# Attention: key stacking issued from ScalarE's queue, and maximum tiles from unit 6

## What was changed

The twelve transfers that stack the keys of the next step leave SyncE's queue. ScalarE issues them, two after the exponential of each of units 0 to 5; those of the first two steps are issued ahead of the loop. SyncE still issues the twelve of the queries. The 64 maximum tiles are spread over units 6 to 30 in place of 8 to 30; the first still waits for all 24 transfers.

```diff
-                for e in range(8, UNITS - 1):
+                for e in range(6, UNITS - 1):
                     places += [e] * (2 if e % 2 == 0 else 5 if (e // 2 - 1) % KEY_TILES >= POOLED else 4)
...
-                for which, target, parts in ((0, queries, (qk_hi, qk_lo, qk_hi)), (1, keys, (qk_hi, qk_hi, qk_lo))):
-                    sp.wait_ge(qk_split, 4 * n + 2 * which + 2)
-                    for row, part in enumerate(parts):
-                        for j in range(G_HEADS):
-                            sp.dma_start(target[row * HEAD:(row + 1) * HEAD, buffer, j, :],
-                                         part[j * HEAD:(j + 1) * HEAD, buffer, which, :]).then_inc(stacked[buffer], 16)
+                sp.wait_ge(qk_split, 4 * n + 2)
+                for row, part in enumerate((qk_hi, qk_lo, qk_hi)):
+                    for j in range(G_HEADS):
+                        sp.dma_start(queries[row * HEAD:(row + 1) * HEAD, buffer, j, :],
+                                     part[j * HEAD:(j + 1) * HEAD, buffer, 0, :]).then_inc(stacked[buffer], 16)
...
-            for i, tile_before in enumerate(before_all[:-1]):
+            def stack_key(n, buffer, place):
+
+                row, j = place // G_HEADS, place % G_HEADS
+                part = (qk_hi, qk_hi, qk_lo)[row]
+                act.wait_ge(qk_split, 4 * n + 4)
+                need(act, scored, (n - 1) * UNITS)
+                act.dma_start(keys[row * HEAD:(row + 1) * HEAD, buffer, j, :],
+                              part[j * HEAD:(j + 1) * HEAD, buffer, 1, :]).then_inc(stacked[buffer], 16)
+
+            for i, tile_before in enumerate(before_all[:2 * KT + 4]):
                 aux(*tile_before, (i + 1) % 2)
+            for place in range(3 * G_HEADS):
+                stack_key(0, 0, place)
+            for i, tile_before in enumerate(before_all[2 * KT + 4:-1]):
+                aux(*tile_before, (i + 2 * KT + 5) % 2)
+            for place in range(3 * G_HEADS):
+                stack_key(1, 1, place)
...
                             exp(n, unit)
+                        if 0 <= unit < 6 and not (is_first(b) and g == 0) and not (is_last(b) and g == GROUPS - 1):
+                            for place in (2 * unit, 2 * unit + 1):
+                                stack_key(n + 1, (g + 1) % 2, place)
```

## What the kernel has to compute

```python
q = _split(lora_linear(x, Wq, bq, Bq, Aq))
k = _split(lora_linear(x, Wk, bk, Bk, Ak))
v = _split(lora_linear(x, Wv, bv, Bv, Av))
scores = jnp.einsum('bhqd,bhkd->bhqk', q, k) * SCALE
attn = jax.nn.softmax(scores, axis=-1)
out = jnp.einsum('bhqk,bhkd->bhqd', attn, v)
...
x = _layernorm(x + _L1_attn_ref(x, ...), axis=-1)
```

## The kernel as it stood

| | |
|---|---|
| time, median of 3 runs | 3208.34 us (3207.06 to 3225.86) |
| span of the profiled execution | 3204.7 us; a device time of its own is not given beside it |
| TensorE matmul busy | 2773.1 us, 87% of the span |
| VectorE busy | 1794.9 us, 56% |
| ScalarE busy | 1067.9 us, 33% |
| GpSimd busy | 654.4 us, 20% |
| granted TensorE clock, mean | 0.941 of full speed |
| ScalarE, attention exponentials | 556.1 us, 512 of 1112 ns each |
| VectorE, attention maxima | 645.8 us, 1024 of 681 ns each (some 16 us of it ahead of the first step) |

### Its profile

How to read it: one execution, slowest core, us unless ns; L and a number is a source line. 1 busy time by engine, 2 the same in 40 slices (tenths; PEclk the granted TensorE clock), 3 DMA queues, 4 the chain that set the end, 5 groups by cost and what they waited for, 6 DMA issues and landing times. The chain is left out here.

```text
span 3204.7 us, 37424 instructions
## 1 busy us (share of the span) xinstructions
PE 2773.1 (87%) x13555; PEld 1268.8 (40%) x13555; DVE 1794.9 (56%) x2682; ACT 1067.9 (33%) x1345; POOL 654.4 (20%) x363
## 2 busy tenths in 40 slices
PE   7999812999999678889989988888998886999998
PEld 6888711555555331222222223222232112444443
DVE  3655577544456445677667674677746653334434
ACT  2222211222222022555335552355525452222222
POOL 0000043000000001334324352233524352000000
PEclk9999956999999677999999999999999898999999
DMA  3112124010012220101001010010101002010010
GB/s 118 53 66 79 40 105 164 15 41 27 26 44 76 76 66 1 47 21 47 21 27 47 21 47 22 27 49 19 47 21 47 21 27 80 27 53 27 26 53 27
DMA packets 80736, 147.84 MB, mean 46 GB/s; under 512 B 15681, under 2 KB 15809, under 8 KB 80193
## 3 DMA queue, kind: packets, MB, share of 16 engines
q1 hardware_dynamic: 78560, 141.22, 14.0%
q10 hardware_dynamic: 2016, 4.52, 0.4%
HBM read 82.40 MB, written 37.88 MB: 38 GB/s over the span
## 5 line engine op out<-in xcount | busy, mean ns | idle before, releaser
L1517 ACT ACTIVATE att_probs<-att_score_ps,att_exp_scale 128x1024 f32<-128x1024 f32 x512 | 556.1, 1112 | 590.2 <-PE att_score_ps L1777 528.9
L1616 DVE TENSOR_REDUCE att_maxes<-att_aux_ps 128x1 f32<-128x512 f32 x1024 | 645.8, 681 | 182.0 <-PE att_aux_ps L1751 179.8
L1751 PE MATMUL att_aux_ps<-att_keys,att_queries 96*128 96x512 f16 x1024 | 377.5, 400 | 127.0 <-DVE att_maxes L1616 100.6
L1433 POOL TENSOR_TENSOR att_prob_sums<-att_probs 128x1024 f32<-128x1024 f32 x64 | 154.2, 2421 | 908.1 <-ACT att_probs L1517 908.1
L1777 PE MATMUL att_score_ps<-att_queries,att_keys 98*128 98x512 f16 x1024 | 311.4, 391 | 23.7 <-ACT att_probs L1517 18.2
L1438 POOL TENSOR_TENSOR att_prob_sums<-att_prob_sums,att_probs 128x1024 f32<-128x1024 f32 x128 | 307.5, 2426 | 31.1 <-ACT att_probs L1517 31.0
L1751 PEld LDWEIGHTS att_aux_ps<-att_keys,att_queries 96*128 96x128 f16 x1024 | 86.6, 97 | 554.0 <-DVE att_maxes L1616 504.5
L1792 PE MATMUL att_mix_ps<-att_probs,att_v 128*32 128x512 f32 x2048 | 280.1, 619 | 0.0
L836 POOL TENSOR_TENSOR ffn_var_eps<-ffn_moments,ffn_eps 128x4 f32<-128x4 f32 x16 | 3.2, 201 | 1007.0 <-DVE ffn_moments L940 1007.0
L973 DVE TENSOR_TENSOR ffn_hidden<-ffn_up_ps,ffn_gated 128x512 f32<-128x512 f32 x88 | 60.7, 690 | 258.9 <-ACT ffn_gated L869 258.9
L976 DVE SCALAR_TENSOR_TENSOR ffn_hidden<-ffn_up_ps,up_scale,ffn_gated 128x512 f32<-128x512 f32 x96 | 71.9, 749 | 231.9 <-ACT ffn_gated L869 231.3
(11 more groups left out here) (188 smaller groups left out, 5011.1 us busy)
## 6 DMA issues: line engine op xcount, KB each, us to landing
ffn_x_tok<-after_stage SPq DMA_DIRECT2D x16, 1024.0 KB, 8.0
att_x_tok<-after_stage SPq DMA_DIRECT2D x16, 1024.0 KB, 6.7
ternary_raw<-in_L_ffn_w SPq DMA_DIRECT2D x3, 2816.0 KB, 18.2
ret_x_t<-in_L_attn_x_T SPq DMA_DIRECT2D x8, 1024.0 KB, 7.1
ret_x_tok<-in_L_attn_x SPq DMA_DIRECT2D x8, 1024.0 KB, 5.2
after_stage<-ret_total SPq DMA_DIRECT2D x8, 1024.0 KB, 5.0
after_stage<-ffn_total SPq DMA_DIRECT2D x8, 1024.0 KB, 5.3
att_queries<-att_qk_hi SPq DMA_DIRECT2D x128, 64.0 KB, 2.0
```

Source lines behind the costliest of these rows:

```text
L1433: nc.gpsimd.tensor_tensor(sums, probs[:, (unit - 2) % PROBS], probs[:, unit % PROBS], ALU.add).then_inc(pooled, 1)
L1517: nc.scalar.activation(probs[:, unit % PROBS], score_ps[:, unit % 2], ACT.Exp, scale=exp_scale[:, 0:1]).then_inc(exp_made, 1)
L1616: nc.vector.tensor_reduce(maxes[:, t // HALVES, t % HALVES:t % HALVES + 1], aux_ps[:, bank], AX.X, ALU.max).then_inc(maxed, 1)
L1751: last = nc.tensor.matmul(aux_ps[:, bank], queries[0:3 * HEAD, buffer, j, qt * P:(qt + 1) * P], keys[0:3 * HEAD, buffer, j, kh * CHUNK:(kh ...
```

## On the chip

New time over old: 1.0132, so slower.

The changed kernel takes 3256.78 us, median of 4 runs (3254.47 to 3258.06), against 3209.11 us of the kernel before (4 runs): a ratio of 1.0132, 95% interval 1.010 to 1.0163, slower by about 42 us by the ratio and 48 us by the medians and by the spans of the two profiles (3204.7 and 3252.7 us). One of the four executions of the kernel before took 3225.86 us, the other three 3207.06 to 3209.88.

A forecast was written before the change was run, and what follows sets the result against it. The prediction took TensorE to set the pace inside attention. Stalls of 2 to 5 us in eleven steps, less 1 us gained in 15 steps, made about +24 us: 3232 us, range 3195 to 3275.

The forecast's parts named there:

- SyncE's queue is not what holds the step, so emptying it gains nothing: SyncE's twelve issues, about 7.5 us a step: removing them alone was put at nearly nothing, since the first maximum ran without waiting.
- The last pair of key transfers goes out behind the exponential of unit 5 and lands later than unit 6 asks for it: Read group-1 step: last pair issued at 1721.3 or later, landing near 1723.5 at best, 1726 if delayed; TensorE stands in unit 6.
- 2 to 5 us in each of eleven steps of groups 1 to 3: Attention, unit 6: TensorE's stall for late keys was put at 2 to 5 us in each of these eleven steps.
- the sum: Whole kernel: stalls of 2 to 5 us in eleven steps, less 1 us in 15 steps, giving about +24 us.
- Nothing for group 0: Attention, group-0 steps: no stall loss was expected, because their projections come later.
- About 1 us gained in every step from thinner maxima: Attention: about five of 64 maximum tiles move into units 6 and 7, thinning the rest, worth perhaps 1 us a step.
- Issues cost 3.9 to 7.5 us of ScalarE per step, less if they hide under an exponential: ScalarE, units 0 to 5: twelve issues cost 3.9 us at its earlier rate, 7.5 at SyncE's, less if hidden.
- a few microseconds: Prologue ahead of the attention loop: it was expected to lose a few microseconds.
- the gain of 15 us: Attention: the thinner maxima's gain of 1 us in each of 15 steps, taken off the stalls.

## Afterwards

### Why the prediction was right on the way and the range, and short on the size

The forecast was 3232 us, 24 us slower, in a range of 3195 to 3275; measured were 3256.78, 48 us slower by the medians. Attention runs in 16 steps, one for each batch element and group of four heads (groups 0 to 3); a step has 32 units, each with one exponential on ScalarE, and in fifteen steps maximum tiles for the next step.

The largest cause that the runs show is a wait that the two halves of the change make together: the first maximum tile is now asked for in unit 6, while the last key transfer is issued during the exponential of unit 5 and lands 2 us later. TensorE, which works in order, stood for the keys in eight of fifteen steps, 29.6 us in all, and behind each of these waits it worked at half clock: eight equal matmuls took 1.93 or 1.94 us there and 1.06 or 1.07 at full clock. With that wait alone taken away the ratio fell from 1.0132 to 1.0067, half of the loss. The other half stays without the wait, and most of it is the clock too: the profile of that run is 29.1 us longer than that of the kernel before, of which 5.6 are a later start of the loop over the steps and 22.4 are TensorE's busy time in it with an unchanged number of matmuls.

- *SyncE's queue is not what holds the step, so emptying it gains nothing.* Right. With the issues moved and the maxima left at unit 8 the kernel was not faster but slower, ratio 1.0042. The Trainium skill, page "DMA: Bandwidth & Descriptors", section "Issuing engines are not separate DMA queues", says that issuing from several engines saves only the issuing time. The trace agrees: the twelve issues cost 0.55 us each on ScalarE where they had cost 0.59 on SyncE, and landing took the same 2.0 us.
- *The last pair of key transfers goes out behind the exponential of unit 5 and lands later than unit 6 asks for it, and TensorE stands there with unit 7's scores behind it.* Right in mechanism. For the group-1 step that it read, the prediction put the landing 15 to 17 us after the step's first exponential; in the changed kernel the first maximum of that step began after 15.2 us, behind a wait of 3.55.
- *2 to 5 us in each of eleven steps of groups 1 to 3.* The size of a wait was right, 3.0 to 4.3 us, but there were eight: 29.6 us where the sum has 11 x 3.5 = 38.5. In three of the four group-2 steps the first maximum comes at 23 to 24 us, when the keys have just landed. Nor is a wait worth its length: taking it away gave back 11.3 us of idle time and 8.6 us of busy time through the clock. The rest of the 29.6 TensorE then stood for other engines: 20.5 us ahead of scores for exponentials instead of 12.4, 90.1 us ahead of maximum matmuls for VectorE instead of 79.8.
- *Nothing for group 0.* This failed. Its four steps lost 7.6 us together without waiting for keys. With the maxima from unit 6 and all issues left on SyncE the ratio was already 1.0046, and in that profile the later three steps of group 0 took 127 to 133 us against 125 to 127.
- *About 1 us gained in every step from thinner maxima.* This failed. TensorE's idle time ahead of maximum matmuls that ended with VectorE's reduction fell from 100.6 to 93.9 us in the whole program, under half a microsecond a step, and no run with maxima from unit 6 was faster than the kernel before, not even the one that had neither a wait for keys nor issues in the loop (ratio 1.0049).
- *Issues cost 3.9 to 7.5 us of ScalarE per step, less if they hide under an exponential.* They take 12 x 0.546 = 6.6 us, and most of it hides: in the group-1 step that the prediction read, the exponential of unit 5 ended 13.4 us after the first one, 1.3 us later than before. Ahead of the loop nothing hides them, and it starts 4.3 us later; the forecast named "a few microseconds" there, but its sum (38.5 less 15) does not hold them.
- *The term that was missing is the clock.* The sum has no entry for it. In attention TensorE's busy time grew by 31.0 of the 43.2 us with an unchanged number of matmuls, the granted clock falling from 0.97 to 0.94; 8.6 of the 31.0 go with the wait. What half speed costs can be estimated from two executions of the same group-1 step in one profile of the changed kernel: 84.5 us at a clock of 0.90, 80.0 us at 0.96. That is about 17 and 6 us at half speed, so 4.5 us for some 10 us, 0.43 for each microsecond. The Trainium skill, page "TensorE: Matmul & The Clock Gate", section "HAM oscillation — how this bites in real kernels", describes a loop that cools TensorE at every wait for a transfer and counts half of the throttled time as lost; the 0.43 is near that. Whole executions of one kernel give a like price: with maxima from unit 6 and no key transfers in the loop it took 3224.27 us at a mean clock of 0.933 and 3236.87 at 0.928, 12.6 us for some 34 more at half speed. Filling the wait with 3.2 us of useless matmuls kept the clock up in six of seven steps and made the kernel some 13 to 16 us faster, which a wait that cost only its own length could not do.

So the total came out inside the range in part by luck: the waits were put too high and the gain of 15 us did not come, while the clock, at 31.0 us the largest term, was left out.

How the loss divides, from the ratios: 0.65% goes with the wait for keys and the clock behind it. The other 0.67% is what tiles and issues cost without that wait. Each half alone cost 0.46% and 0.42%; a kernel with neither, which kept only the issues ahead of the loop, still showed 0.26% (0.06 to 0.47). What stays open is why the clock falls without a wait for keys. It falls behind the first maximum in none of the seven steps of groups 1 and 3 with maxima from unit 8, and in three to seven of them in the kernels with maxima from unit 6 and nothing filled in, most often where ScalarE also issues; no run held the clock fixed or filled the shorter idle stretches there (1.28 and 1.42 us in one step whose clock fell, 1.27 and 1.42 in one whose clock did not).

### What to carry to other kernels

Before a consumer is moved earlier in an in-order engine, the landing of its last producer is to be compared with the new place: here a transfer issued in unit 5 fed a tile in unit 6, and TensorE stood 29.6 us for it. Issuing earlier is not landing earlier: with all twelve issues behind units 0 to 2 the kernel took 3254.34 us, as long as the change. Two changes that each cost little are to be priced together where one sets the other's wait. An idle stretch of TensorE is to be entered in the sum with the clock that follows it, read from the granted clock and from the durations of equal matmuls behind it; and a kernel whose wait is gone is to be read for the clock once more, since here half of the loss stayed.

### What the runs showed of the hardware that was not expected

- A transfer's issue overlapped the exponential that ScalarE was executing: in one group-1 step of the changed kernel the issue of 0.55 us at 1737.95 lies inside the exponential from 1737.57 to 1738.68.
- An issue of 30 rows from on-chip memory to on-chip memory took 820 ns on ScalarE's queue, one of 32 rows 546 ns; the partitions written differed as well (98 to 127), so which of the two makes it dearer is open.
- Beside two loads of 1 MB the four last key transfers of a step, of 64 KB each, took 6.5 us to land, the eight before them 2.0 (medians, with the issues put behind units 0 to 2).
- More matmuls meant less time: 98 useless matmuls ahead of seven waits, some 13 to 16 us less.
- The clock fell without a wait for a transfer: with the key wait taken away the eight matmuls behind the first maximum still took 1.94 us in five of seven steps of groups 1 and 3; with maxima from unit 8 they took 1.06 or 1.07 in all seven.
